# Second-stage layer norms by the statistics instruction, with the root in the same round, and transfers given out per tile

**Trace summary.** The page is one execution under the profiler, slowest core; times in us unless marked ns, Lnnn a source line. Parts: engine busy times, 40 slices in busy tenths (PEclk is TensorE's granted clock), DMA queues, the critical chain, the costliest instruction groups (busy, mean ns, idle before and its releaser), DMA issues. The chain is left out here.

```text
span 845.9 us, 14017 instructions
## 1 busy us (share of the span) xinstructions
PE 696.3 (82%) x4374; PEld 484.3 (57%) x4374; DVE 661.4 (78%) x1843; ACT 546.1 (65%) x1179; POOL 466.6 (55%) x324
## 2 busy tenths in 40 slices
PE   1898899999998278778898889887677878999995
PEld 0544444444444178767777777776455634777773
DVE  4788899989986200699999899898999865688884
ACT  0687888888887356667877777775455443555552
POOL 1287888887886400567777777777777730000000
PEclk9999999999999779999999999999888989999997
DMA  6178999999999987699999999996889879788843
GB/s 160 51 199 244 276 258 270 273 269 255 280 277 313 340 291 315 249 350 363 311 383 402 387 319 387 402 393 209 299 298 307 314 248 365 283 304 303 303 156 131
DMA packets 185883, 243.94 MB, mean 288 GB/s; under 512 B 6988, under 2 KB 138316, under 8 KB 178124
## 3 DMA queue, kind: packets, MB, share of 16 engines
q1 hardware_dynamic: 184908, 242.31, 84.8%
q10 hardware_dynamic: 896, 0.69, 0.3%
HBM read 142.32 MB, written 100.66 MB: 287 GB/s over the span
## 5 line engine op out<-in xcount | busy, mean ns | idle before, releaser
L665 PE MATMUL psum<-w_proj,rows_turned 64*128 64x320 f32 x1024 | 193.7, 478 | 27.4 <-DVE x_centred L543 9.5
L665 PEld LDWEIGHTS psum<-w_proj,rows_turned 64*128 64x128 f32 x1024 | 82.6, 187 | 118.9 <-DVE x_centred L543 33.3
L622 ACT ACTIVATE two_gates<-psum,small 128x192 f32<-128x192 f32 x352 | 125.2, 418 | 28.1 <-PE psum L665 25.4
L1112 PE MATMUL psum<-wide 128*128 128x128 f32 x832 | 100.9, 281 | 20.1 <-ACT wide L1200 20.1
L1112 PEld LDWEIGHTS psum<-wide 128*128 128x128 f32 x832 | 98.5, 198 | 20.9 <-issue 20.7
L963 ACT ACTIVATE squares<-psum 128x128 f32<-128x128 f32 x280 | 70.7, 277 | 61.1 <-PE psum L943 60.3
L1424 POOL TENSOR_TENSOR centred<-big,small 128x512 f32<-128x512 f32 x64 | 65.3, 1042 | 74.7 <-DVE small L1328 74.7
L943 PE MATMUL psum<-squares,v_t 128*128 128x128 f32 x560 | 100.3, 299 | 3.0 <-DVE squares L1015 1.0
L1151 PEld LDWEIGHTS psum<-w_out,turned 128*128 128x128 f32 x512 | 67.6, 211 | 50.9 <-ACT turned L1221 49.9
L1413 POOL TENSOR_TENSOR x_centred<-x,small 128x1024 f32<-128x1024 f32 x32 | 60.8, 1901 | 65.0 <-DVE small L1310 65.0
L1151 PE MATMUL psum<-w_out,turned 128*128 128x128 f32 x512 | 71.8, 299 | 26.4 <-ACT turned L1221 26.4
(11 more groups left out here) (151 smaller groups left out, 1430.8 us busy)
## 6 DMA issues: line engine op xcount, KB each, us to landing
x_in<-in_x SPq DMA_DIRECT2D x64, 512.0 KB, 6.1
pair<-ab_scratch SPq DMA_DIRECT2D x26, 1024.0 KB, 9.9
wide<-ab_scratch SPq DMA_DIRECT2D x22, 1024.0 KB, 11.9
x_in<-g_scratch SPq DMA_DIRECT2D x32, 512.0 KB, 7.4
x_scratch<-x SPq DMA_DIRECT2D x32, 512.0 KB, 7.6
wx_scratch<-wide SPq DMA_DIRECT2D x30, 512.0 KB, 10.8
g_scratch<-two_gates SPq DMA_DIRECT2D x22, 512.0 KB, 7.0
ab_scratch<-x SPq DMA_DIRECT2D x11, 1024.0 KB, 6.3
```

The costliest lines, as they stand in the source:

```text
L622: last = act.activation(gates[u % 3][:, r, par * GATES:(par + 1) * GATES], psum[:, bank + par, par * 2 * C:par * 2 * C + GATES], ACT.Sigmo ...
L665: last = pe.matmul(psum[:, bank + par, 0:PROJ], rows_turned[rows, u % 2, r, :], w_proj[rows, weight_places[par]], start=True, stop=True)
L1112: last = pe.matmul(psum[:, q, c * P:(c + 1) * P], a_rows[:, q, 2 * c + par, :], b_ring[s][:, 4 * q + c, par], start=par == 0, stop=par == 1)
```

**Starting point.**

| What | Value |
|---|---|
| median of three runs | 850.29 us |
| the profiled execution | 847.67 us, span 845.9 us |
| TensorE matmul busy | 696.3 us (82%) |
| VectorE busy | 661.4 us (78%) |
| ScalarE busy | 546.1 us (65%) |
| GpSimd busy | 466.6 us (55%) |
| HBM traffic over the span | 287 GB/s |
| residuals of the rounds (L1355) | 32, first at 357.3 us, last at 678.3 us |

**Computes.**

```python
z = layer_norm(ln_c(x))                        # over the 64 channels of a token
A = sigmoid(z @ gate1_w + gate1_b) * (z @ linear1_w + linear1_b) * m
B = sigmoid(z @ gate2_w + gate2_b) * (z @ linear2_w + linear2_b) * m
G = sigmoid(z @ gate_w + gate_b)
vals = einsum('bikc,bjkc->bijc', A, B)         # 64 products of 256 x 256 x 256
x = x + G * (layer_norm(vals, ...) @ out_w + out_b) * m
t = tokens(x)                                  # 65,536 tokens, one sequence
Wx = batch_norm(layer_norm(t) @ W.T)           # statistics over all tokens
y_t = sigmoid(Wx_t + y_(t-1) @ V.T)            # scan over all tokens, in order
out = x + y
```

**Change tried.** In the second stage both layer norms get their mean and their sum of squared deviations from `bn_stats`, one instruction for each pair of tokens (it gives two triples, one of even and one of odd elements, and the pattern puts one token in each). Before, VectorE summed, ScalarE squared the centred values, and VectorE summed those. Both squares on ScalarE and the means on VectorE go. VectorE's order in a round is new: the statistics of `vals` and `x2` first, then the root's ten dependent steps for both in the same round, spread in groups between the other work. GpSimd's order was: centre x2 (lag 3), centre vals (lag 0), scale vals (lag 1), scale x2 (lag 4); it is now: scale vals (lag 1), centre vals (lag 0), scale x2 (lag 4), centre x2 (lag 3), and the scaling takes the root of the round before. SyncE loads A a round earlier, as soon as its tile has been copied; it loads the gate as soon as its own tile is free, and stores the W rows at a lag of 6 rounds in place of 7. The first stage and the scan are as they were.

```diff
@@ SyncE @@
-                sp.wait_ge(quad_done, 2 * (NCG - FIRST) + 2)
-                load_a(sp, NCG, a_ld[a_slot(NCG)])
+                for n in (NCG, NCG + 1):
+                    sp.wait_ge(a_in_rows, 2 * (n - FIRST) + 2)
+                    load_a(sp, n, a_ld[a_slot(n)])
                 def body(it0, u0, products):
                     t = UM * it0 + u0
-                    if products and t + NCG + 1 < NB:
-                        n = t + NCG + 1
+                    n = t + NCG + 1
+                    if products and n < NB and not b_is_there(n):
                         sp.wait_ge(quad_done, 2 * (n - 2) + 2)
-                        if not a_is_there(n):
-                            load_a(sp, n, a_ld[a_slot(n)])
-                        if not b_is_there(n):
-                            load_b(sp, n, b_ld[b_slot(n)])
-                    it, u = lag(it0, u0, 7, UM)
+                        load_b(sp, n, b_ld[b_slot(n)])
+                    n = t + NCG + 2
+                    if products and n < NB and not a_is_there(n):
+                        sp.wait_ge(a_in_rows, 2 * (n - 2) + 2)
+                        load_a(sp, n, a_ld[a_slot(n)])
+                    it, u = lag(it0, u0, 6, UM)
                     if exists(it, u, UM, NB):
                         e = UM * it + u
                         sp.wait_ge(wx_kept, 2 * e + 2)
...
+                        after(sp, gated, e - 1)
+                        sp.sem_inc(taken, 1)
+                        sp.dma_start(x_in[:, 2 + u, :]..., block_tokens(g_d, ...)).then_inc(x_ld2[u], 16)
                         after(sp, x2_ready, e - 1)
                         sp.sem_inc(taken, 1)
                         sp.dma_start(x_in[:, u, :]..., block_tokens(x[0], ...)).then_inc(x_ld2[u], 16)
-                        sp.dma_start(x_in[:, 2 + u, :]..., block_tokens(g_d, ...)).then_inc(x_ld2[u], 16)
@@ ScalarE @@
-                        act.wait_ge(x_centred, e + 1)
-                        after(act, x_sum2, e)
-                        act.activation(squares[:, 1, :], x2_centred[:, u, :], ACT.Square).then_inc(x_squares, 1)
...
-                        act.wait_ge(v_centred, e + 1)
-                        after(act, v_sum2, e)
-                        act.activation(squares[:, 0, :], centred[:, u, :], ACT.Square).then_inc(v_squares, 1)
@@ VectorE @@
-                            half = slice(h * ROWS, (h + 1) * ROWS)
-                            dve.tensor_reduce(x_sums[:, u, half], groups(x2[:, u, :])[:, half, :], AX_X,
-                                              ALU.add).then_inc(x_sum, 1)
+                            for r in range(4 * h, 4 * h + 4):
+                                dve.bn_stats(stats[:, u0, 1, r, :], x2[:, u, r * P:(r + 1) * P].rearrange(
+                                    "p (t c) -> p c t", t=2)).then_inc(x_stats, 1)
...
-                            dve.tensor_reduce(v_sums[:, u, h * ROWS:(h + 1) * ROWS], vals_block(e)[:, h], AX_X,
-                                              ALU.add).then_inc(v_sum, 1)
+                            tokens = vals_block(e)[:, h].rearrange("p (r t) c -> p r c t", t=2)
+                            for r in range(4):
+                                dve.bn_stats(stats[:, u, 0, 4 * h + r, :], tokens[:, r]).then_inc(v_stats, 1)
...
-                        dve.tensor_reduce(sums2_vx[:, 1, :], groups(squares[:, 1, :]), AX_X, ALU.add).then_inc(x_sum2, 1)
...
-                        dve.tensor_reduce(sums2_vx[:, 0, :], groups(squares[:, 0, :]), AX_X, ALU.add).then_inc(v_sum2, 1)
...
-                    sum_x2(0)
-                    deviations(0, 0)
-                    sum_x2(1)
-                    deviations(1, 1)
-                    sum_vals(0)
-                    deviations(2, 2)
-                    mean_x2()
-                    deviations(3, 3)
-                    sum_vals(1)
-                    deviations(4, 4)
+                    stats_vals(0)
+                    stats_vals(1)
+                    stats_x2(0)
+                    stats_x2(1)
+                    deviations(0, 1)
                     batch_statistics(0)
-                    deviations(5, 5)
-                    mean_vals()
-                    deviations(6, 6)
-                    deviations(7, 7)
-                    deviations(8, 8)
-                    deviations(9, 9)
+                    deviations(2, 5)
                     gate()
+                    deviations(6, 7)
                     batch_statistics(1)
+                    deviations(8, 9)
                     residual()
@@ GpSimd, the centring of vals (that of x2 likewise), now behind the scaling @@
-                        pool.wait_ge(v_mean, e + 1)
+                        pool.wait_ge(v_stats, ROWS * e + ROWS)
...
-                                spread_over(v_neg[:, u, h * ROWS:(h + 1) * ROWS]), ALU.add)
+                                spread_over(moments[:, u, 0, h * ROWS:(h + 1) * ROWS, 1]), ALU.subtract)
```

More of the change, by code:

```diff
@@ L705, in metaformer_layer @@
         x2_st = [sem(f"x2_stored_{s}") for s in range(UM)]
-        v_sum = sem("v_sum")
-        v_mean = sem("v_mean")
+        v_stats = sem("v_stats")
         v_centred = sem("v_centred")
-        v_squares = sem("v_squares")
-        v_sum2 = sem("v_sum2")
         v_root = sem("v_root")
@@ L719, in metaformer_layer @@
         x2_ready = sem("x2_ready")
-        x_sum = sem("x_sum")
-        x_mean = sem("x_mean")
+        x_stats = sem("x_stats")
         x_centred = sem("x_centred")
-        x_squares = sem("x_squares")
-        x_sum2 = sem("x_sum2")
         x_normed = sem("x_normed")
@@ L739, in metaformer_layer @@
         vals = big[:].rearrange("p (s j c) -> p s j c", s=2, c=C)
-        v_sums, v_neg, x_sums, x_neg = (small[:, 2 * n:2 * n + 2, :] for n in range(4))
-        sums2_vx = small[:, 8:10, :]
+        stats_vx = small[:, 0:12, :].rearrange("p a b -> p (a b)")
+        stats = stats_vx.rearrange("p (s a r f) -> p s a r f", s=2, a=2, f=6)
+        moments = stats_vx.rearrange("p (s a g f) -> p s a g f", s=2, a=2, f=3)
         var_vx, once_vx, twice_vx = (psum[:, 7, n * 2 * GRP:(n + 1) * 2 * GRP] for n in range(3))
@@ L1055, in body @@
                         e = UM * it + u
+                        after(sp, gated, e - 1)
+                        sp.sem_inc(taken, 1)
+                        sp.dma_start(x_in[:, 2 + u, :].rearrange("p (h f) -> p h f", h=2),
+                                     block_tokens(g_d, image_half(e), token_rows(e))).then_inc(x_ld2[u], 16)
                         after(sp, x2_ready, e - 1)
@@ L1060, in body @@
                                      block_tokens(x[0], image_half(e), token_rows(e))).then_inc(x_ld2[u], 16)
-                        sp.dma_start(x_in[:, 2 + u, :].rearrange("p (h f) -> p h f", h=2),
-                                     block_tokens(g_d, image_half(e), token_rows(e))).then_inc(x_ld2[u], 16)
                     it, u = lag(it0, u0, 2, UM)
@@ L1244, in body @@
                                        ACT.Copy).then_inc(x_turned, 1)
-                    it, u = lag(it0, u0, 3, UM)
-                    if exists(it, u, UM, NB):
-                        e = UM * it + u
-                        act.wait_ge(x_centred, e + 1)
-                        after(act, x_sum2, e)
-                        act.activation(squares[:, 1, :], x2_centred[:, u, :], ACT.Square).then_inc(x_squares, 1)
-                    it, u = it0, u0
-                    if exists(it, u, UM, NB):
-                        e = UM * it + u
-                        act.wait_ge(v_centred, e + 1)
-                        after(act, v_sum2, e)
-                        act.activation(squares[:, 0, :], centred[:, u, :], ACT.Square).then_inc(v_squares, 1)
                     if more:
@@ L1269, in _ @@
             def _(dve):
-                dve.memset(sums2_vx, 1.0).then_inc(roots, 1)
+                dve.memset(stats_vx, 1.0).then_inc(roots, 1)
                 dve.wait_ge(roots, 1)
@@ L1275, in deviations, with stats_x2 @@
                     def deviations(first, last):
-                        if isinstance(t, int) and not 1 <= t < NB + 4:
+                        if isinstance(t, int) and not t < NB + 3:
                             return
-                        base = CHM * (t - 1) + 1
+                        base = CHM * t + 1
                         if first == 0:
[L1282 to L1288, removed]
+                            after(dve, x_stats, ROWS * (t - 2 if not isinstance(t, int) else min(t - 2, NB)))
+                            after(dve, v_stats, ROWS * (t + 1 if not isinstance(t, int) else min(t + 1, NB)))
+                            after(dve, v_normed, t - 1 if not isinstance(t, int) else min(t - 1, NB))
+                            after(dve, x_normed, t - 4)
+                            dve.tensor_scalar(var_vx, moments[:, u0].rearrange("p a g f -> p (a g) f")[:, :, 2],
```

(69 more changed lines are left out.)

**Estimate beforehand.** VectorE was taken to bound the rounds behind the products, with TensorE and full DMA engines limiting product rounds. Gains of 12, 11 and about 4 us sum to 27 of 850, discounted to 24: 826 us, 8 in 10 between 811 and 843.

**Outcome.** Run time went down by 4.7%.

| | before | after |
|---|---|---|
| median | 848.58 us (4 runs, 843.3 to 851.53) | 809.47 us (4 runs, 806.48 to 809.73) |
| ratio | | 0.9534, 95% interval 0.949 to 0.9579 |
| the profiled execution | 847.67 us, span 845.9 us | 809.33 us, span 807.5 us |
| VectorE busy | 661.4 us | 613.5 us |
| ScalarE busy | 546.1 us | 484.8 us |

A forecast was written before the change was run, and what follows sets the result against it.

The forecast's parts named there:

- the price of the product rounds: Rounds with products running: TensorE's 9.3 us a round and full DMA engines leave only 0.5 us for each of 24, 12 us.
- VectorE gets 1.9 us a round of work less: Second-stage rounds: reductions and means removed, about 122 us of short statistics added; net 60 us over 32 rounds, 1.9 us each.
- 0.3 us come back for the root: VectorE's rounds: the root's ten dependent steps, no longer interleaved with long work, give back about 0.3 us a round.
- The short statistics: VectorE, 16 a block: 256 of the same shape cost 61.2 us in the first stage, so 512 cost about 122 us.
- The rounds behind the products: Roughly 9 rounds after the products, where VectorE sets the pace: 1.2 us gained each, 11 us.
- The Wx store a round earlier: End of the kernel: the chain's 7.57 us wait for a Wx store; giving it out a round earlier is worth about 4 us net.
- The prediction's way to a loss: Earlier loads push aside x, gate and store transfers the residual needs; 0.3 us a round lost, 860 us; slower given 0.06.
- ScalarE's two squares off: ScalarE in each second-stage round: two squares fewer, some 2.1 us less work.
- The tie to GpSimd in the same round: ScalarE's dependence on GpSimd within a round, said to go with the two squares; no separate size given.
- The discount of 3 us: Whole kernel: the summed gain of 27 us of 850 was discounted to 24, giving 826 us.

**Why the prediction was wrong in size.**

Forecast was 826 us (811 to 843), a gain of 24 us; measured were 809.5 us, a gain of 39. The direction held, the size did not. The step that failed is the price of the product rounds, 0.5 us each because the DMA engines were said to be full: they were not. What held the rounds back beside VectorE was the order of the transfers: a store that the prediction had priced at the end only, and the loads of A and the gate, whose earlier issue it had given no price.

**The main cause.** Before the change two things took about 10 us a round, and the change removed both. One is VectorE: with only the transfers changed, the product rounds took 10.1 us with VectorE busy 49.48 of 50 us, and the kernel 833.4 us (ratio 0.986). The other is a loop through the store of the Wx rows: with a lag of 7 rounds the store was given out behind a residual and four or five other transfers, landed some 11 us later, and ScalarE could not overwrite the tile before. With the new computation and the transfers of before, the chain from a residual to the next but one took 19.9 us, and 9.5 us a round over the last eight rounds. With only the computation changed the kernel took 843.9 us (ratio 0.997, interval 0.9933 to 1.0008): the lighter VectorE brought next to nothing, because the loop stayed. Both together brought 39 us, where the two alone brought 12 and 1. One number shows the loop's worth: the kernel with only the computation changed, with the store's lag set to 6 and nothing else took 819.4 us, 24.5 us less; the earlier loads then took off the last 10. The final kernel with the lag put back to 7 took 830.2 us, 20.7 us more, and with 1.6 us a round of statistics added on VectorE 827.0 us, 17.5 us more.

**VectorE gets 1.9 us a round of work less, and 0.3 us come back for the root: mechanism and net right, both terms too small.** The pace that VectorE sets went from 10.1 us a round (with the new transfers and the old computation) to 8.5 us behind the products: 1.6 us, the net that was forecast (the forecast of 8.8 us started from the round of 10.4 us, which held waits too). But 163.8 us of reductions and 18.1 us of means gave way to 106.1 us of statistics, which is 75.8 us or 2.4 us a round, so 0.8 us a round came back in place of 0.3. Where they came back was not traced, and that the net fits is in part luck. The short statistics cost 0.207 us each in place of the 0.239 forecast; eight in a row took 1.59 us in the chain, 0.199 us each, though a single one is 0.28 us long. The Trainium skill, "VectorE: DVE Perf Modes", section on the TRN2 errata, gives VectorE 58 cycles plus one an element at 0.96 GHz, which would be an estimate of 194 ns for 128 elements. The trace's 0.199 us from one to the next agrees; the 0.28 us of a single one do not.

**The rounds behind the products, 9 at 1.2 us, 11 us: too small.** They were 8 and gained 14.6 us, 1.8 each. I had kept back a part of VectorE's 1.6 us for no row that I could name, and the last two rounds went down to 7.1 us.

**The product rounds, 24 at 0.5 us, 12 us: the step that failed.** I had reasoned that TensorE's 9.3 us and full DMA engines left little room. The first four rounds, in which TensorE has no product with W yet, gained 5.8 us; the next 19 gained 13.2 us, 0.69 each: 19.0 us in all. TensorE's part of the argument fits: the rounds settled at 9.9 us, with TensorE busy 45.94 of 50 us (9.1 a round) and waiting 13.0 us in 16 waits between 400 and 560 us for ScalarE's copy, 0.8 each; that it sets the 9.9 us was not tried in a run. The DMA part fails: the share stood at 1.00 with 369 GB/s before, and at 1.01 to 1.03 with 393 to 409 GB/s after. The Trainium skill, "Perfetto Trace Analysis", calls occupancy misleading for the 16 DMA engines (section on the most-contended engine) and bounds a single core at about 435 GB/s (section on engine utilization). By this the 369 GB/s were no ceiling, and the trace agrees, with 409 GB/s in a window of the final kernel. What held these 23 rounds, beside VectorE's 10.1 us, was the order of the transfers. The new computation took 242.9 us for them with the transfers of before, 236.8 with the store a round earlier, and 221.7 with the earlier loads too (profiled executions; the middle one took 5.7 us more than its median, so the loads' part is rather less than the 15.1 us).

**The Wx store a round earlier, 4 us at the end only: mis-placed.** The end did gain 6.2 us. But I took the 7.57 us wait at the end for a single event. It was one turn of a loop that had already touched the product rounds: there ScalarE waited for the same store before it could overwrite the tile. This row is of the kernel before, 400 to 560 us (us in total, times, longest):

```profile
ACT wide L1194 <- DMA wx_scratch<-wide: 11.0, 7, 1.9
```

It was passed over, since VectorE was 94% busy. In the product rounds all the new transfers together brought the old computation from 10.57 to 10.1 us, 0.5 us a round; how much of that is the store was not tried. In the last 8 rounds they brought nothing (80.3 and 80.9 us), so the loop did not bind there as long as VectorE's work was the old one. Its real weight shows when VectorE is lighter: then it is what stands in the way.

**The earlier loads were not counted at all.** With the store at a lag of 6 but all other transfers as before the new computation took 819.4 us; so they bring 10 us by the medians. In the profiled executions the first four rounds differ by 8.9 us (42.9 against 34.0) and the next 19 by 6.2. The prediction's way to a loss, that earlier loads push aside the transfers on which the residual waits, did not happen.

**ScalarE's two squares off, some 2.1 us a round: their time has no part in it.** Put back in the final kernel, with nobody reading them, they left it at 809.3 us and the rounds at 9.9 and 8.5 us. The tie to GpSimd in the same round, which also went, was not put back by itself.

**The discount of 3 us, taken for caution, was a loss without a reason.** The gap between the 24 us forecast and the 38.4 us of the profiled executions is 7.0 us in the first 23 rounds, 3.6 behind the products, 2.2 at the end and these 3.0, less 1.4 us lost before the first residual, which the prediction did not have.

**What to carry to other kernels.**

A wait that shows only now and then before the busiest engine may belong to a loop of nearly the same length: before a gain is counted on one engine, follow each store that must land before its tile is used again, from the event that lets the queue give it out, and divide by the rounds that it spans. Where two limits stand side by side, removing one shows little of its worth: the halves of this change brought 1 and 12 us alone, and 39 together. In a queue that one engine gives out in order, the place of a transfer behind a wait counts as much as its size: one round earlier was worth 24.5 us with the old loads and 20.7 us with the new ones, for the same bytes.

**What the runs showed of the hardware that had not been expected.**

The DMA share of a window is no measure of room left: at a share of about 1.0 the kernels here moved 369, 383, 393 and 409 GB/s in windows of 50 us. A 512 KB transfer of the same rows landed after 12.8 us (median, 400 to 560 us, kernel before) when it was given out right behind four or five others (within 4 us), and after 7.8 us in the final kernel, where at most one other had been given out in the 4 us ahead, at a higher total rate (372 against 397 GB/s).

TensorE's granted clock was 0.83 in 600 to 650 us before and 1.00 after: a mean between its levels of 1.2 and 2.4 GHz in the one, and the upper level in the other. TensorE was busy 34.49 and 38.56 us there. Busy time alone does not order the clocks: with statistics added on VectorE it was 29.66 us at 0.93. What sets the clock in these rounds stays open.

At the end of the kernel before the fall can be seen. Behind the last products TensorE stood idle 3.90 us, up to 688.82 us, while the store landed. Then the clock was 0.50, the lower level, and the same pair of products took 2.07 us that took 1.12 us seven microseconds later, at the upper level (first the windows, in the columns used above; then the chain):

```profile
686.00:688.00 2.00, 0.00 (x0) 0.00 (x0) 1.65 (x6) 0.00 (x0) 0.33 (x1) 0.76 0.99 404
688.00:690.00 2.00, 1.18 (x2) 0.66 (x3) 1.13 (x4) 0.60 (x1) 0.00 (x0) 0.50 1.03 422
690.00:692.00 2.00, 2.00 (x9) 1.38 (x8) 0.88 (x4) 0.60 (x1) 1.41 (x1) 0.50 0.53 215
...
694.00:696.00 2.00, 1.88 (x7) 0.70 (x6) 0.24 (x1) 0.60 (x1) 0.00 (x0) 1.00 0.85 283
```

```profile
680.53 7.57 DMA wx_scratch<-wide
...
688.82 2.07 PE psum L1126 x2
690.90 1.71 PE psum L1162 x8
...
695.78 1.12 PE psum L1126 x2
696.90 0.89 PE psum L1162 x8
```

In the final kernel there is no such idle stretch, and the clock is 1.00 from 640 to 668 us. So a part of the 6.2 us gained at the end is clock and not wait: 1.8 us in these two rows alone.
